# A mixture-of-experts layer: one shared-expert block moves from the routing stage to the last stage, and the routed loop's end is written out

**Profiler page.** The page is one execution under the profiler, slowest core; times in us unless marked ns, Lnnn a source line. Parts: engine busy times, 40 slices in busy tenths (PEclk is TensorE's granted clock), DMA queues, the critical chain, the costliest instruction groups (busy, mean ns, idle before and its releaser), DMA issues.

```text
span 940.0 us, 14732 instructions
## 1 busy us (share of the span) xinstructions
PE 868.4 (92%) x4944; PEld 683.5 (73%) x4953; DVE 628.9 (67%) x1369; ACT 418.1 (44%) x844; POOL 564.6 (60%) x704
## 2 busy tenths in 40 slices
PE   3899999999999999999999998999889999999970
PEld 2678778778778778778778777678767777777750
DVE  5997977877977867867867878877413323333486
ACT  2752743743743743733833823631133333333355
POOL 2387397397397496486486386104257777777243
PEclk9999999999999999999999999999999999999995
DMA  7000100100100100100000050431433333323686
GB/s 260 1 1 1 46 1 1 46 1 1 45 1 1 46 1 1 45 1 1 1 2 1 1 182 23 146 73 35 165 104 103 103 100 104 102 100 102 202 267 196
DMA packets 42072, 61.42 MB, mean 65 GB/s; under 512 B 4807, under 2 KB 32295, under 8 KB 41759
## 3 DMA queue, kind: packets, MB, share of 16 engines
q1 hardware_dynamic: 32123, 37.22, 12.4%
q0 software_dynamic: 7056, 19.28, 6.3%
q10 hardware_dynamic: 2836, 4.18, 1.3%
HBM read 37.60 MB, written 23.07 MB: 65 GB/s over the span
## 4 chain that ended last, share of the span: by engine, by line
PE 54%; DVE 18%; POOL 16%; issue 5%; ACT 5%; DMA 1%; SPq 0%; POOLq 0%; DVEq 0%; ACTq 0%
PE W L788 9%; PE W L495 5%; PE W L497 4%; PE W L496 4%; POOL yg L1684 3%; POOL dx L1680 3%; PE Y L841 3%; PE O L841 3%; PE X L488 3%; PE O L733 2%; PE Y L733 2%; DVE g_lo L1077 2%; ACT ygn L1466 2%; PE I L757 2%; DVE mid L1055 2%
## 5 line engine op out<-in xcount | busy, mean ns | idle before, releaser
L788 PE MATMUL W<-w_s,he_sh 128*128 x300 | 101.4, 460 | 1.7 <-ACT he_sh L1539 1.7
L1713 POOL DMA_INDIRECT xl<-normed_x,gidx x75 | 73.6, 982 | 31.6 <-issue 20.7
L1055 DVE TENSOR_TENSOR_SCAN mid<-X,ident 128x512 f32<-128x512 f32 x64 | 77.6, 1220 | 19.4 <-PE X L613 17.6
L1727 POOL DMA_INDIRECT routed_y<-ob,sidx x72 | 71.2, 988 | 28.8 <-issue 19.2
L1466 ACT ACTIVATE ygn<-yg 128x512 f32<-128x512 f32 x32 | 20.2, 631 | 147.8 <-POOL yg L1684 147.8
L1285 DVE TENSOR_TENSOR he_sh<-he_sh,W 128x176 f32<-128x176 f32 x74 | 25.0, 338 | 89.4 <-ACT he_sh L1530 85.8
L495 PE MATMUL W<-split_h,split_w 128*128 128x512 f32 x176 | 80.9, 459 | 0.9 <-DVE partsT L1047 0.3
L1530 ACT ACTIVATE he_sh<-W 128x176 f32<-128x176 f32 x74 | 23.5, 317 | 117.2 <-PE W L788 117.2
L788 PEld LDWEIGHTS W<-w_s,he_sh 128*128 128x128 f32 x300 | 56.6, 190 | 22.2 <-issue 2.4
L497 PE MATMUL W<-split_h,split_w 128*128 128x512 f32 x176 | 69.7, 396 | 0.0
L496 PE MATMUL W<-split_h,split_w 128*128 128x512 f32 x176 | 69.4, 394 | 0.0
(11 more groups left out here) (317 smaller groups left out, 2692.8 us busy)
## 6 DMA issues: line engine op xcount, KB each, us to landing
yl<-routed_y SPq DMA_DIRECT2D x32, 256.0 KB, 3.7
xa<-x SPq DMA_DIRECT2D x8, 512.0 KB, 3.9
w_s<-w SPq DMA_DIRECT2D x1, 2816.0 KB, 9.9
mixed_x<-xa SPq DMA_DIRECT2D x5, 512.0 KB, 2.9
xa_rest<-mixed_x SPq DMA_DIRECT2D x5, 512.0 KB, 6.0
shared_y<-yst SPq DMA_DIRECT2D x10, 256.0 KB, 2.1
sl<-shared_y SPq DMA_DIRECT2D x20, 128.0 KB, 4.0
out<-xa_rest SPq DMA_DIRECT2D x20, 128.0 KB, 3.1
```

Of the source, the lines that this page charges most:

```text
L788: mm = pe.matmul(bk[:, 0:w], xT[:, k, :], w12_s[:, k, cols], start=(k == 0), stop=(k == KD - 1))
L1055: dve.tensor_tensor_scan(L[:, h, :], X[(h + 1) % 2][:, :], ident4[:, :, :].rearrange("p c t -> p (c t)"), 0.0, ALU.mult, ALU.add).then_inc ...
L1713: pool.indirect_dma_start(xl[:, n % XL, :], None, xn_dram, column(gidx, min(n, SJ - 1))).then_inc(s_g[n % XL], 16)
L1727: pool.indirect_dma_start(yr_dram, column(sidx, n), ob[:, n % 4, :], None).then_inc(s_sc[n % 4], 16)
```

**Old kernel.**

| stage (us of the span) | what the trace shows |
|---|---|
| 660 to 680 | PE busy 17.34 of 20 us, granted clock 0.93 |
| 684.36 | first turn of a gathered tile |
| 730 to 800 (in the loop) | PE busy 70.00 of 70 us, DVE 21.35, ACT 24.72, POOL 53.23; 101 GB/s of DMA |
| 872.37 | first product of shared block 5 |
| 880 to 890, 890 to 900, 900 to 910 | PE 9.28, 8.72, 9.22; DVE 8.37, 6.56, 9.26; 316, 194, 262 GB/s |
| 910 to 920 | PE 2.81, DVE 7.59, 297 GB/s |
| 920 to 930, 930 to 940 | PE 0; DVE 8.49, 4.73; 246, 105 GB/s |

**Computes.**

```python
def _L0_ffn_ref(x, gate_w, w1, w2, w3, sw1, sw2, sw3):       # x: the normed 4096 x 256 tokens
    logits = xf @ gate_w.T
    probs = jax.nn.softmax(logits.astype(jnp.float32), axis=-1)
    topk_p, topk_i = jax.lax.top_k(probs, K)                  # K = 2 of E = 8
    comb = (jax.nn.one_hot(topk_i, E) * topk_p[..., None]).sum(axis=1)
    h1 = jnp.einsum('nc,eic->eni', xf, w1)                    # I = 176 for each routed expert
    h2 = jnp.einsum('nc,eic->eni', xf, w2)
    h = jax.nn.silu(h1) * h2
    eo = jnp.einsum('eni,eci->enc', h, w3)
    y = jnp.einsum('enc,ne->nc', eo, comb)
    sh = jax.nn.silu(xf @ sw1.T) * (xf @ sw2.T) @ sw3.T       # shared expert, 2 * 176 wide
    return y + sh
...
    x = x + _layernorm(_L0_ffn_ref(_layernorm(x), ...))
```

**Modification.** Shared block 4 (all of it: halves, gate, down) is taken out of the routing stage and goes to the head of the last stage, so `HB` is 4. The one-hot rounds on VectorE and the inverse products on TensorE move up accordingly, the load of the routed experts' weights `w12_s` is issued when block 2's halves are done (was: block 3's), and the buffers `grid` and `dst` share memory with the one-hot matrices. The routed stage has 71 tiles (the most that 4096 tokens can fill) in place of 72: 64 in the loop, and seven written out, without the turns and first products of tiles beyond the last. The last stage alternates stored and fresh blocks; `last_adds` follows one group behind the mixes.

```diff
-        HB = 5
+        HB = 4
-    return -(-most // 8) * 8
+    return most, -(-most // 8) * 8
+    ST, SJ = slot_tiles(x.shape[0])
+    LOOPED = ST // 8 * 8
...
-        SEQ = [0, 1, 2, 10, 11, 3, 12, 13, 4, 5, 14, 15, 6, 7, 8, 9]
+        SEQ = [0, 1, 8, 9, 2, 3, 10, 11, 4, 5, 12, 13, 6, 7, 14, 15]
...
-                if q == 3:
-                    sp.wait_ge(h2_done, 3 * 4)
+                if q == 1:
+                    sp.wait_ge(h2_done, 3 * 3)
                     sp.dma_start(w12_s[:], w12_d[:, :, SH:]).then_inc(s_w12, 16)
...   TensorE, before the loop
             down(2)
+            inverse(2)
             halves(3, 1)
             halves(3, 2)
-            inverse(2)
-            halves(4, 0)
+            inverse(3)
             down(3)
-            halves(4, 1)
-            halves(4, 2)
-            inverse(3)
-            down(4)
...   TensorE, the routed stage
-            with pe.Fori(0, SJ // 8) as j:
+            with pe.Fori(0, LOOPED // 8) as j:
...
-            pe.wait_ge(he_ready, SJ + 2)
-            pe.wait_ge(het_ready, SJ + 1)
-            pe.wait_ge(y_used, SJ + 2)
-            pe.wait_ge(silu_ready, SJ + 2)
+            es = {k: held_value(k) for k in range(3)}
+            for q in range(ST - LOOPED):
+                n = LOOPED + q
+                if n + 3 < ST:
+                    es[q + 3] = expert_of(n + 3)
+                    pe.wait_ge(s_g[(n + 3) % XL], 16 * ((n + 3) // XL + 1))
+                    turn_x(n + 3, (n + 3) % XL)
+                pe.wait_ge(het_ready, n + 1)
+                if n + 1 < ST:
+                    pe.wait_ge(he_ready, n + 2)
+                    turn(n + 2, (q + 1) % 2)
+                second_of(n, q, es[q])
+                if n + 3 < ST:
+                    pe.wait_ge(xt_ready, n + 4)
+                    eid_first(es[q + 3], q + 3)
+            pe.wait_ge(y_used, ST + 2)
...   VectorE, before the loop
             gate_sh(3, 0)
             one_hots(2)
+            one_hots(3)
             gate_sh(3, 1)
-            gate_sh(3, 2)
-            one_hots(3)
-            gate_sh(4, 0)
-            gate_sh(4, 1)
...
-            gate_sh(4, 2)
+            gate_sh(3, 2)
...   VectorE, the last stage (ScalarE's squares and silu_sh move alike)
+            gate_sh(4, 0)
+            gate_sh(4, 1)
+            gate_sh(4, 2)
+            mix(0)
+            mix(1)
             gate_sh(5, 0)
-            mix(0)
-            gate_sh(5, 1)
-            gate_sh(5, 2)
-            mix(1)
-            gate_sh(6, 0)
             mix(2)
             mix(3)
             last_adds(0)
             mix(4)
-            gate_sh(6, 1)
-            gate_sh(6, 2)
+            gate_sh(5, 1)
+            gate_sh(5, 2)
             mix(5)
-            gate_sh(7, 0)
+            gate_sh(6, 0)
             last_adds(1)
             mix(6)
             mix(7)
+            last_adds(2)
+            gate_sh(6, 1)
+            gate_sh(6, 2)
+            mix(8)
+            mix(9)
+            gate_sh(7, 0)
+            last_adds(3)
+            mix(10)
+            mix(11)
+            last_adds(4)
             gate_sh(7, 1)
             gate_sh(7, 2)
-            for g in range(4, NT // CH):
-                last_adds(g - 2)
-                mix(2 * g)
-                mix(2 * g + 1)
-            last_adds(NT // CH - 2)
-            last_adds(NT // CH - 1)
+            mix(12)
+            mix(13)
+            last_adds(5)
+            mix(14)
+            mix(15)
+            last_adds(6)
+            last_adds(7)
...   GpSimd, gathers and scatters
-            for n in range(SJ):
-                if n + XL < SJ + 3:
+            for n in range(ST):
+                if n + XL < ST:
```

More of the change, by code:

```diff
@@ L79, in build @@
     NB = NT // CH
-    SJ = slot_tiles(x.shape[0])
+    ST, SJ = slot_tiles(x.shape[0])
+    LOOPED = ST // 8 * 8
     TOK = x.shape[0]
@@ L240, in turned @@
             return scope.enter_context(nc.sbuf_tensor(f"fr{n}", [P, 2 * KD * TB], F32R))[:].rearrange("p (a k n) -> p a k n", a=2, k=KD)
-        fr = {n: turned(ctx, n) for n in range(HB, NB)}
-        for n in (1, 2, 3, 4, 0):
+        fr = {n: turned(ctx, n) for n in (5, 6, 7, 4)}
+        for n in range(HB):
             fr[n] = turned(halved, n)
@@ L259, in build @@
         RC = [sr(f"RC{q}", [P, NT * NE])[:] for q in range(5)]
-        grid = sr("grid", [P, SJ * NE])[:]
+        grid = one_s[:].rearrange("p a k m -> p (a k m)").bitcast(F32)[:, 0:SJ * NE]
         posf = sr("posf", [P, 2, NT])
@@ L266, in build @@
         val_b = sr("val_b", [P, 2, 2, NT], BF16)
-        dst = sr("dst", [P, 4, SJ])
+        dst = one_j[:].rearrange("p a k j -> p (a k j)").bitcast(F32)[:, 0:4 * SJ].rearrange("p (q j) -> p q j", q=4)
         dsi = sr("dsi", [P, 2, SJ], I32)
@@ L414, in _ @@
                     sp.dma_start(ys_d[:, t:t + 2, :], yst[:, b, :].rearrange("p (c d) -> p c d", c=2)).then_inc(s_ysd[b], 16)
-            for landed in s_sc:
-                sp.wait_ge(landed, 16 * (SJ // 4))
+            for k, landed in enumerate(s_sc):
+                sp.wait_ge(landed, 16 * len(range(k, ST, 4)))
             for b in range(2):
@@ L823, in _, with second_of @@
                 pe.reg_load(held[k], eid[0:1, k:k + 1])
-            with pe.Fori(0, SJ // 8) as j:
+            def second_of(n, q, e):
+                pe.wait_ge(y_used, n + 1)
+                for k in range(2):
+                    mm = pe.matmul(YO[q % 2][:, 0:DM], heT[:, q % 2, k, :],
+                                   w3_s[:, bass.ds(e * 2 + k, 1), :].rearrange("p s d -> p (s d)"),
+                                   start=(k == 0), stop=(k == 1))
+                mm.then_inc(ry_done, 1)
+            with pe.Fori(0, LOOPED // 8) as j:
                 es = {k: held_value(k) for k in range(3)}
@@ L838, in _ @@
                     turn(n + 2, (q + 1) % 2)
[L839 to L844, removed]
+                    second_of(n, q, e)
                     pe.wait_ge(xt_ready, n + 4)
@@ L1299, in _ @@
             four_tiles(0, False)
-            with dve.Fori(1, SJ // 4) as j:
+            with dve.Fori(1, LOOPED // 4) as j:
                 four_tiles(j, True)
+            for n in range(LOOPED, ST):
+                if n + 2 < ST:
+                    dve.wait_ge(het_done, n + 1)
+                    gate(n % 2, n + 3)
+                dve.wait_ge(ry_done, n + 1)
+                dve.wait_ge(s_sc[n % 4], n // 4 * 16)
+                dve.tensor_copy(ob[:, n % 4, :], YO[n % 2][:, 0:DM]).then_inc(y_used, 1)
             def mix(u):
@@ L1523, in _ @@
             silu_sh(3, 1)
-            silu_sh(4, 0)
-            store_sh(3)
-            silu_sh(4, 1)
             def silu(a, n):
@@ L1547, in _ @@
             take_h(0, 1)
-            with act.Fori(0, SJ // 4) as j:
+            with act.Fori(0, LOOPED // 4) as j:
                 for q in range(4):
@@ L1553, in _ @@
                     take_h((q + 1) % 2, n + 2)
+            for n in range(LOOPED, ST - 1):
+                if n + 2 < ST:
+                    silu(n % 2, n + 3)
+                if n + 3 < ST:
+                    take_x((n + 1) % 2, n + 4)
+                take_h((n + 1) % 2, n + 2)
             def norm_four(g):
@@ L1566, in square, with squares @@
                 act.activation(yl[:, s % YL, 0:DM], acc[:, s % AL, :], ACT.Square, accum_out=sq5[:, s % AL:s % AL + 1]).then_inc(sq_done, 1)
+            def squares(*tiles):
+                for s in tiles:
+                    square(s)
+            silu_sh(4, 0)
+            silu_sh(4, 1)
             silu_sh(5, 0)
+            squares(0, 1, 2, 3, 4, 5)
+            norm_four(0)
+            squares(6, 7)
             silu_sh(5, 1)
+            squares(8, 9)
             silu_sh(6, 0)
[L1571 to L1574, removed]
+            norm_four(1)
+            squares(10, 11, 12, 13)
+            norm_four(2)
+            squares(14, 15)
             silu_sh(6, 1)
[L1576 to L1587, removed]
+            squares(16, 17)
+            silu_sh(7, 0)
+            norm_four(3)
+            squares(18, 19, 20, 21)
+            norm_four(4)
+            squares(22, 23)
+            silu_sh(7, 1)
+            squares(24, 25)
+            norm_four(5)
+            squares(26, 27, 28, 29)
+            norm_four(6)
+            squares(30, 31)
+            norm_four(7)
         @block.gpsimd
@@ L1711, in gather @@
             def gather(n):
-                pool.indirect_dma_start(xl[:, n % XL, :], None, xn_dram, column(gidx, min(n, SJ - 1))).then_inc(s_g[n % XL], 16)
+                pool.indirect_dma_start(xl[:, n % XL, :], None, xn_dram, column(gidx, n)).then_inc(s_g[n % XL], 16)
             for stored in s_xn:
```

**Forecast.** TensorE was taken as the limit: 10.4 us gained before the loop, 6.7 us at its end, then a last stage from 855.3 to 923.6 us, against 940.0 before. It predicted 923 us, range 915 to 931.

**After the run.** New time over old: 0.9827, so faster.

The changed kernel takes 925.06 us (median of 4 runs, 923.89 to 926.11) against 941.53 us (median of 4 runs) for the kernel before on the same chip: ratio 0.9827, 95% interval 0.9808 to 0.9847, or 16.5 us less. Its profiled execution took 923.89 us and has a span of 922.0 us.

What follows compares the result with a forecast made beforehand.

Steps and rivals of the forecast that it cites:

- the sum: Whole kernel: the end of the span falls at 923.6 us against 940.0, 16.4 us less.
- Before the loop: Stretch up to the loop's first turn: without block 4 that turn comes at 674.0, not 684.4, 10.4 us earlier.
- The wait for that product: Before the loop: TensorE, ready at 656.0, waits 1.7 us for GpSimd's third product, which ends at 657.7.
- the rest of the stretch: Before the loop, after TensorE's third inverse product (1.2 us): the old stretch from 669.3 to 684.4 as it stands, 15.1 us.
- The end of the routed stage: After tile 70's first product: four iterations, 10.0 us, give way to a 3.3 us chain; 6.7 us less.
- The last stage: From 855.3: first down product 10.9 us in, periods of 13.7 us, fourth at 907.3, then mixes and finish; end at 923.6.
- The rival: Last stage: VectorE's queue holds gates behind mixes waiting for loads; four periods grow to 19 us, about 945 us; slower 0.04.

**Why the prediction was right, and where its reason was not.**

**Main cause.** The kernel before kept TensorE busy nearly without a gap up to its last shared block and then left it idle for the last 27 us, while the last groups of four tiles were still mixed and normalized at 6.4 us a group. The change takes one block's TensorE work out of the stretch before the loop, which gets 9.1 us shorter, and puts it into a stage whose length hardly depends on it: in the new order of tiles that last stage took 65.6 us with three blocks and 66.0 and 66.6 in two traces with four (67.6 with three blocks in the old order). And the change leaves out one routed tile and three first products beyond the last, 5.9 us. With the written-out tail alone the kernel took 934.68 us (ratio 0.9921), with the moved block and the new order but the old loop 932.70 us (0.9912), with all of it 925.06 us (0.9827; the product of the two is 0.9834). With tail and new order but no moved block it took 932.21 us (0.9909), so the moved block alone is worth the step from 0.9909 to 0.9827, about 7.7 us.

**The time.** 923 us was forecast, 915 to 931, and 925.06 measured. Of the span the sum had 16.4 us less; the trace has 18.0 us less, and the medians 16.5. Stretch by stretch the forecast was 1.3 and 0.8 us too good and 1.7 us too bad, and 2.0 us came from a stretch that the change doesn't touch; that they cancel as far as they do is luck.

**Before the loop: right in kind, 1.3 us too good.** The forecast was a gain of 10.4 us, from GpSimd's third product for the routing matrices to the first gathered tile; it is 9.1. The wait for that product came as said (1.44 us for 1.7). The term that was mis-sized is the rest of the stretch, taken over unchanged from the kernel before: in the new order TensorE waits 1.39 us for the fourth such product as well. VectorE's one-hot matrix for it took 4.20 us, where the same operation takes 2.29 us when GpSimd is idle. It started at 653.62, while GpSimd's product ran until 655.67, and ended at 657.82, 2.15 us after GpSimd was done. The 9.1 us compare two traces in which the down product ahead of the loop began at a low clock and its first half took 4.46 and 4.43 us; in other traces that half took 2.87 to 5.49 us after the same wait of 2.66 us, so the stretch varies by up to 1.6 us from run to run.

**The end of the routed stage: 0.8 us too good.** 6.7 us were forecast and 5.9 found. The sum had four more iterations, 10.0 us, in the kernel before and a chain of 3.3 us in the changed one, both from the end of tile 70's first product. The traces have 9.5 us (862.85 to 872.37) and 3.6 us (851.77 to 855.35): the last iteration ends with its first product, which the last stage follows at once, and in the chain the two tiles ahead of the last have second products of their own to make. The last stage began at 855.35; the forecast was 855.3, since a 2.0 us earlier start, which the change had no part in, made up for both errors.

**The last stage: the right length from a wrong limit.** The forecast took TensorE as the limit: 10.9 us to the first down product, three periods of 13.7 us to the fourth, 5.5 us for it, then 1.8 us of mixes and 9.0 us to the end. The stage came out at 66.6 us against 68.3 forecast, but not for that reason. This is the step that failed. TensorE's periods are 12.15 us where it doesn't wait, and when its last product was brought forward, so that TensorE ended at 905.0 us in place of 911.3, the stage stayed at 66.4 us. With only a third of the matmuls in its wide products TensorE was 14.5 us less busy, and the stage was 66.3 us. With VectorE's last adds cut to 8 columns it was 66.0 us. Of the three cuts only that of ScalarE's norms counted: on 8 columns, which saves 0.83 us in each group of four, the stage fell to 61.5 us. ScalarE's queue holds the last two squares of a group behind the norms of the group ahead, GpSimd's scales need those squares, and the next norms need the scales: 2.07 + 0.8 + 3.4 us and short waits, 6.44 us for one group in the trace; the mean distance of the eight groups is 6.56 us. Four of the seven distances end with that wait for GpSimd. The other three end with squares that waited for a mix of VectorE, and the longest of them, 7.38 us, also starts with the norms. The busy shares hide this, since ScalarE and GpSimd take turns: from 855 to 922 us ScalarE is busy 34.5 and GpSimd 23.9 of 67 us.

**The order of the last stage.** The forecast gave it no price. With the alternating order but only three blocks the last stage was 65.6 us, against 68.0 with the old order and the same routed stage: 2.4 us by the traces, not resolved by the times (ratios 0.9909 and 0.9921 with overlapping intervals). The fourth block costs 0.4 to 1.0 us of that.

**The rival.** The strongest way to a slower kernel was that gates behind waiting mixes would stretch TensorE's periods to 19 us. Such a wait exists, but only once at that size, 4.0 us at the last down product. It didn't come from loads: VectorE's gate waited for ScalarE, whose part of it stood behind norms and squares. With that part and the gates moved ahead the wait was 0.78 us and the kernel took 924.17 us against 925.06, with overlapping intervals of the ratios (0.9822 and 0.9827).

**What stays open.** What limits the last stage once norms, adds and wide products are all cut (60.8 us, groups 5.77 us apart) wasn't settled. GpSimd's 3.4 us in the ring and VectorE's gates and mixes on the longer way were read from the trace, not changed by a run. The three single cuts rest on one run each. Nor was a shorter ring tried that computes the full result.

**What to carry to other kernels.**

Work of the busiest engine is worth moving into a stage that another chain paces, and the first thing to find is that stage's length with and without it, not the engine's busy share. Where a stage repeats at a spacing that is longer than any engine's work for one period (here 6.56 us a group, beside 6.1 us of TensorE's work and some 5.9 of VectorE's), follow the queue orders around one period and add up the ring, and look whether every period ends with the same wait; then thin one member of the ring and see whether the spacing follows. A software pipeline of depth three that runs to a rounded-up count pays for the rounding and for three tiles of lead beyond the end; writing out the last few tiles gave 5.9 us of that back here.

**What the runs showed of the hardware.**

A multiplication on GpSimd held up a VectorE operation that began during it. In the changed kernel the operation on one_s is recorded as 3.60 and 4.20 us where it began while GpSimd multiplied, and both times it ended 2.15 us after GpSimd's product; begun with GpSimd idle it takes 2.29 us. The lines of the timeline:

```profile
636.41 3.28 POOL L1744 TENSOR_TENSOR val_j<-one_j,val_b 128x1152 bf16<-128x1152 bf16 x1 [39.22 <-DVE one_j L1254]
...
638.24 3.60 DVE L1252 TENSOR_TENSOR one_s<-pjb,iota_b 128x2048 bf16<-128x2048 bf16 x1
...
648.76 2.29 DVE L1252 TENSOR_TENSOR one_s<-pjb,iota_b 128x2048 bf16<-128x2048 bf16 x1
...
652.39 3.28 POOL L1744 TENSOR_TENSOR val_j<-one_j,val_b 128x1152 bf16<-128x1152 bf16 x1 [5.93 <-DVE one_j L1254]
...
653.62 4.20 DVE L1252 TENSOR_TENSOR one_s<-pjb,iota_b 128x2048 bf16<-128x2048 bf16 x1
```

The Trainium skill, "SBUF — State Buffer", section "SBUF: two separate sides", says that the pair of ports that the two engines share is an exclusive lock for the whole instruction and not a split of bandwidth, also between a VectorE instruction with two inputs in SBUF, as this one, and a GpSimd instruction that reads SBUF; the trace agrees, with 2.15 us left after GpSimd's end. Not every VectorE operation is held up: the one on he_sh at 644.42 us, one of whose inputs is a matmul's result, took 0.68 us in the middle of GpSimd's product (643.19 to 646.47), as it does elsewhere. The opposite direction, a VectorE operation that holds up GpSimd, is not shown here.

The granted clock differs between executions after the same idle time. Ahead of 585 us TensorE waits 2.93 us in the kernel before and 2.92 us in the changed one; then the clock is 0.66 for 5 us in the first and 1.00 in the second (start and end, length, busy us and number of instructions of TensorE, its weight loads, VectorE, ScalarE and GpSimd, then granted clock, DMA share and GB/s; the kernel before first):

```profile
585.00:590.00 5.00, 5.00 (x26) 4.35 (x25) 3.92 (x9) 3.93 (x6) 0.00 (x0) 0.66 0.38 131
```

```profile
585.00:590.00 5.00, 4.49 (x34) 4.13 (x35) 4.79 (x12) 4.20 (x7) 0.00 (x0) 1.00 0.33 118
```

The 2.0 us ahead of the change go with this, and they are no part of it. From the product after that wait to GpSimd's third product the engines have the same work in all these kernels. It takes 66.9 us in the four traces with a full clock there (the changed kernel, and it with the old loop, with the earlier gates and with last adds of 8 columns), 68.2 and 68.4 us in those with norms of 8 columns and with fewer wide products, where the clock was 0.70 and 0.66 from 585 to 590 us, and 69.9 us in three with a second such stretch from 595 to 605 us: the kernel before, the one with the tail alone and the one with all three cuts. With the tail and the new order alone it took 69.5 us, the clock being 0.53 from 585 to 590 us. Of the 3.0 us between the kernel before and the changed one 2.0 are left, as the changed one began this product 1.0 us later (585.51 and 584.56). The clock also fell after the idle time ahead of down products: after 4.0 us in the changed kernel the first half of the product took 5.49 us (the granted clock is 0.50 from 903 to 908 us, which is 1.2 GHz), after 0.78 us, with VectorE's last gates moved ahead, it took 2.86 us. Ahead of the loop the same half, after the same wait of 2.66 us, took 2.87 us with the tail and the new order but no moved block, 4.43 us in the changed kernel and 5.49 us in the runs with adds or norms of 8 columns. The Trainium skill, "TensorE: Matmul & The Clock Gate", Part 1, says that the number of slow matmuls varies from run to run of the same kernel; these traces agree, as far as different kernels with the same work up to that point can.

More than half of a norm's time on ScalarE stays when its columns are cut from 256 to 8: four norms of 256 columns take 2.07 us and four of 8 columns 1.24 us.
